# Batch 0 of the second expert layer prepared within the autocorrelation layer

**Trace summary.** One profiled execution on the slowest core, in us unless ns is written; L12 is line 12 of the kernel. 1 busy time (PEld: TensorE's weight loads), 2 busy tenths in 40 slices (PEclk: granted clock), 3 DMA queues, 4 the chain that ended last, 5 costly groups with the idle time before them and its releaser, 6 DMA issues.

```text
span 2919.6 us, 38384 instructions
## 1 busy us (share of the span) xinstructions
PE 2713.5 (93%) x14432; PEld 1347.2 (46%) x14432; DVE 1630.3 (56%) x2990; ACT 1578.2 (54%) x2687; POOL 308.4 (11%) x259
## 2 busy tenths in 40 slices
PE   7999999999799889998899999979989999999986
PEld 3434344343475556776333333357743343434333
DVE  5777778777375554442111221145677777777844
ACT  1677767777401112010677878922237777777762
POOL 2010100100111001111010110021211001010001
PEclk7899989999899988999999999989979999999987
DMA  5423334321200002000834535130042343234200
GB/s 112 68 34 35 57 38 65 46 31 16 88 1 29 1 1 65 1 1 8 141 45 68 67 58 66 13 91 1 3 65 49 43 68 41 30 56 49 32 1 29
DMA packets 68588, 125.13 MB, mean 43 GB/s; under 512 B 20963, under 2 KB 45102, under 8 KB 64950
## 3 DMA queue, kind: packets, MB, share of 16 engines
q1 hardware_dynamic: 67254, 120.25, 26.9%
q10 hardware_dynamic: 1152, 2.44, 0.3%
HBM read 42.11 MB, written 2.10 MB: 15 GB/s over the span
## 4 chain that ended last, share of the span: by engine, by line
PE 80%; DVE 10%; ACT 4%; issue 2%; SPq 2%; DMA 1%; ACTq 0%; POOL 0%; POOLq 0%; DVEq 0%
PE psum L190 53%; PE psum L708 19%; PE psum L1903 6%; DVE mpart L897 5%; ACT probs L775 3%; SPq L1013 1%; PE psum L279 1%; PE psum L718 1%; PE psum L1896 0%; DVE x L1336 0%; SPq L1014 0%; PE psum L727 0%; DVE stats L306 0%; DVE hrow L331 0%; ACTq L1013 0%
## 5 line engine op out<-in xcount | busy, mean ns | idle before, releaser
L775 ACT ACTIVATE probs<-psum 128x512 f32<-128x512 f32 (+3 forms) x2080 | 1279.5, 693 | 384.5 <-PE psum L190 382.7
L897 DVE TENSOR_REDUCE mpart<-psum 128x2 f32<-128x804 f32 x1024 | 976.5, 991 | 316.3 <-PE psum L190 306.7
L708 PE MATMUL psum<-probs,vt 128*17 128x512 f32 (+1 forms) x4992 | 667.9, 610 | 1.4 <-ACT probs L775 1.4
L190 PE MATMUL psum<-qst,kst 50*128 50x512 f32 (+3 forms) x2496 | 608.8, 452 | 12.7 <-ACT probs L775 5.0
L190 PEld LDWEIGHTS psum<-qst,kst 50*128 50x128 f32 (+3 forms) x2496 | 269.6, 185 | 417.0 <-issue 257.3
L190 PE MATMUL psum<-kst,qst 48*128 48x402 f32 x2048 | 417.2, 429 | 47.7 <-DVE mpart L897 45.6
L190 PEld LDWEIGHTS psum<-kst,qst 48*128 48x128 f32 x2048 | 198.8, 196 | 357.2 <-issue 174.7
L190 PE MATMUL psum<-wv,ctxT 128*128 128x256 f32 (+1 forms) x624 | 181.5, 419 | 1.5 <-DVE kp_lo L878 0.5
L190 PE MATMUL psum<-ctxT,wk 128*128 128x512 f32 (+1 forms) x384 | 158.0, 541 | 23.5 <-DMA ctxT<-in_ctxT 22.4
L708 PEld LDWEIGHTS psum<-probs,vt 128*17 128x17 f32 (+1 forms) x4992 | 84.8, 96 | 199.8 <-issue 160.7
L190 PEld LDWEIGHTS psum<-wv,ctxT 128*128 128x128 f32 (+1 forms) x624 | 109.8, 194 | 78.1 <-issue 58.8
(11 more groups left out here) (319 smaller groups left out, 2735.3 us busy)
## 6 DMA issues: line engine op xcount, KB each, us to landing
kst<-kp_hi SPq DMA_DIRECT2D x144, 200.1 KB, 5.9
ctxT<-in_ctxT SPq DMA_DIRECT2D x36, 512.0 KB, 5.3
kst<-kp_lo SPq DMA_DIRECT2D x72, 200.1 KB, 5.4
qst<-qp_hi SPq DMA_DIRECT2D x144, 64.0 KB, 4.6
kst<-kp_hi SPq DMA_DIRECT2D x84, 100.1 KB, 2.9
qst<-qp_lo SPq DMA_DIRECT2D x72, 64.0 KB, 5.1
kst<-kp_lo SPq DMA_DIRECT2D x42, 100.1 KB, 2.9
stage<-in_L_ffn_W SPq DMA_DIRECT2D x16, 256.0 KB, 4.2
```

What stands on the lines that cost most here:

```text
L190: last = e.matmul(dst, lhsT, rhs, start=i == 0, stop=i == len(pairs) - 1)
L708: t = e.matmul(c.bank(self.acc)[32 * h:32 * h + VW, :], self.vt[0:kn, kc, self.head(g, h), :], p[0:kn, h % self.wide, :], start=kc == 0, s ...
L775: e.activation(self.probs[n % slots][0:kn, :, :], c.psum[0:kn, k:k + self.wide, :], ACT.Exp if softmax else ACT.Sigmoid, scale=DH ** -0.5) ...
L897: e.tensor_reduce(self.mpart[:, :, p * (SEQ // P) + qt, i], c.psum[:, k:k + 2, 0:MAX_WIDTH], AX.X, ALU.max).then_inc(c.drained(k), 1)
```

**Timings so far.**

| | us |
|---|---|
| median of 3 runs | 2926.37 (2923.85 to 2928.18) |
| the profiled execution, its own time | 2921.35 |
| its span in the profile | 2919.6 |
| PE (TensorE) busy | 2713.5 (93%) |
| DVE (VectorE) busy | 1630.3 (56%) |
| ACT (ScalarE) busy | 1578.2 (54%) |
| POOL (GpSimd) busy | 308.4 (11%) |
| products of `f1_first` with masked rows (L1903), three groups | 94.7 + 92.2 + 91.8 |

**Computes.**

```python
    x = x + _L1_xattn_ref(_layernorm(x, axis=-1), ctx_1024, ctx_1024, L1_xattn_Wq, ...)   # autocorrelation, 16 heads
    x = x + _L1_ffn_ref(_layernorm(x, axis=-1), L1_ffn_W_router, L1_ffn_W1, L1_ffn_b1, L1_ffn_Wo, L1_ffn_bo, ...)

def _L1_ffn_ref(hidden_states, W_router, W1, b1, Wo, bo, ln_gamma, ln_beta):      # H = 256, I = 1024, E = 4
    x = hidden_states.reshape(-1, H)
    logits = x @ W_router
    expert_idx = jnp.argmax(logits, axis=-1)
    h = jnp.einsum('th,ehi->tei', x, W1) + b1
    h = jax.nn.gelu(h, approximate=False)
    onehot = jax.nn.one_hot(expert_idx, E, dtype=x.dtype)
    intermediate = jnp.einsum('te,tei->ti', onehot, h)
    y = intermediate @ Wo + bo + x
    y = _layer_norm(y, ln_gamma, ln_beta)
```

**Modification.** Phase 3's gates, split rows, masked rows, bias and first weight piece (`w1_first`) get tiles that live through phases 1 to 3. The contexts and rows of phase 2 lie at the address of the masked rows; the expert layer before (phase 1) uses two of the masked slots for its own split rows, and phase 2's integer iota uses the place of the split rows. Phase 2's list now holds `f1_piece` 0 and 1, and batch 0's ready and mask steps, and no longer the norm of batch 2, which phase 3 now does itself ahead of that batch. GpSimd's constants for the gates, and the clearing of the gate tile on VectorE, are done at the start of phase 2. The bodies of the steps are the same; they move into functions that both phases call.

```diff
 class Autocorrelation:
     def work(self, sc, mine):
-        self.ctx = [c.sbuf(sc, "ctx", [P, KC, SEQ]) for _ in range(BATCH)]
-        self.iota_i, self.iota = c.sbuf(sc, "iota_i", [P, SEQ], I32), c.sbuf(sc, "iota", [P, SEQ])
-        self.hrows, self.crows = ([c.sbuf(sc, name, [P, FC, DM]) for _ in range(2)] for name in ("hrows", "crows"))
+        self.ctx, rows = self.following.context, self.following.rows
+
+        self.iota_i, self.iota = self.following.hpair.lo[:, 0, :].bitcast(I32), c.sbuf(sc, "iota", [P, SEQ])
+        self.hrows, self.crows = rows[0:2], rows[2:4]
...
-        for b, at in enumerate((5.0, 5.15, 5.42)):
+        for b, at in enumerate((5.0, 5.15)):
             placed += spread(self.norm.steps(f + 1, b), at, at + 0.3)
+
+        self.following.last_read = ("l1_spec", f, "v", BATCH - 1, 2)
+        placed += zip((4.96, 5.05), self.following.piece_steps(0, 2))
+        placed += spread(self.following.ready_steps(0), 5.31, 5.39) + spread(self.following.mask_steps(0), 5.39, 5.45)
...
     def vector(self, e):
+        self.following.clear(e)
...
+            elif self.following.owns(step):
+                self.following.vector_step(e, step)
...
     def gpsimd(self, e):
+        self.following.prepare(e)
...
 class FeedForward1:
     def place(self, sc):
+        self.gates = Gates(c, sc, self.f, 8, 1)
+        self.hotT = [c.sbuf(sc, "hotT", [8, SEQ], F32R) for _ in range(2)]
+        self.hotb = [c.sbuf(sc, "hotb", [8, SEQ], BF16) for _ in range(2)]
...
+        self.w1_first = c.pair(sc, "w1_first", [P, KC, E1, P])
+        self.hpair = c.pair(sc, "hpair", [P, KC, SEQ])
+
+        with ExitStack() as place:
+            self.context = [c.sbuf(place, "ctx", [P, KC, SEQ]) for _ in range(BATCH)]
+            self.rows = [c.sbuf(place, "rows", [P, FC, DM]) for _ in range(4)]
+        self.masked = c.pair(sc, "masked", [P, E1, KC, SEQ])
...
-        placed = [((-0.45, -0.4, 0.01)[n] if n < 3 else 0.09 * (n - 2), ("f1_piece", f, n)) for n in range(self.PIECES)]
+        placed = [(0.01 if n == 2 else 0.09 * (n - 2), step) for n, step in enumerate(self.piece_steps(2, self.PIECES), 2)]
         for g in range(BATCH):
-            ready = self.norm.steps(f, g) if g in mine else []
-            ready += [("logits", f, g)] + self.gates.largest_steps(g) + [("idle",), ("f1_turn", f, g), ("f1_half", f, g)]
-            placed += spread(ready, g - 0.95, g - 0.35)
-
-            placed += spread([("f1_expert", f, g, ex) for ex in range(E1)], g - 0.25, g - 0.2)
+            if g:
+                placed += spread((self.norm.steps(f, g) if g in mine else []) + self.ready_steps(g), g - 0.95, g - 0.35)
+
+                placed += spread(self.mask_steps(g), g - 0.25, g - 0.2)
...
+    def ready_steps(self, g):
+
+        f = self.f
+        return [("logits", f, g)] + self.gates.largest_steps(g) + [("idle",), ("f1_turn", f, g), ("f1_half", f, g)]
+
+    def mask_steps(self, g):
+        return [("f1_expert", self.f, g, ex) for ex in range(E1)]
+
+    def piece_steps(self, begin, end):
+        return [("f1_piece", self.f, n) for n in range(begin, end)]
...
 class Phases:
+    OWN_NORMS = {0: 0, 3: 2}
...
-                    self.all[f].work(working, range(BATCH) if f == 0 else [BATCH - 1])
+                    self.all[f].work(working, range(self.OWN_NORMS.get(f, BATCH - 1), BATCH))
```

More of the change, by code:

```diff
@@ L1162, with __init__ @@
 class RowPairs:
-    def __init__(self, c, sc, f, norm):
-        self.c, self.f, self.norm = c, f, norm
-        self.slots = [c.pair(sc, "hpair", [P, KC, SEQ]) for _ in range(2)]
+    def __init__(self, c, f, norm, slots):
+        self.c, self.f, self.norm, self.slots = c, f, norm, slots
     def __getitem__(self, g):
@@ L1189, with __init__ @@
 class FeedForward0:
-    def __init__(self, c, norm, f):
-        self.c, self.norm, self.f = c, norm, f
+    def __init__(self, c, norm, f, later):
+        self.c, self.norm, self.f, self.later = c, norm, f, later
     def place(self, sc):
@@ L1214, in work @@
         self.dT = c.sbuf(sc, "dT", [E0, TOK])
-        self.h = RowPairs(c, sc, f, self.norm)
+        self.h = RowPairs(c, f, self.norm, [self.later.masked[:, i, :, :] for i in range(2)])
         self.we = c.pair(sc, "we_pair", [P, KC, E0, DM])
@@ L1375, with __init__ @@
     HALF = NB // 2
-    def __init__(self, c, norm, f):
-        self.c, self.norm, self.f = c, norm, f
+    def __init__(self, c, norm, f, following):
+        self.c, self.norm, self.f, self.following = c, norm, f, following
     def place(self, sc):
@@ L1451, in work @@
             placed += zip(places, [("l1_time", f, b, i) for i in range(KC)] + [("l1_proj", f, b, t0) for t0 in (0, 2)])
-        for b, at in enumerate((5.0, 5.15, 5.42)):
+        for b, at in enumerate((5.0, 5.15)):
             placed += spread(self.norm.steps(f + 1, b), at, at + 0.3)
+        self.following.last_read = ("l1_spec", f, "v", BATCH - 1, 2)
+        placed += zip((4.96, 5.05), self.following.piece_steps(0, 2))
+        placed += spread(self.following.ready_steps(0), 5.31, 5.39) + spread(self.following.mask_steps(0), 5.39, 5.45)
         self.order = in_order(placed)
         ring = Ring(*range(8))
-        banked = ("l1_crow", "l1_dft", "l1_spec", "l1_corr", "l1_kturn", "l1_kspec", "l1_time", "l1_proj", "n_turn")
+        banked = ("l1_crow", "l1_dft", "l1_spec", "l1_corr", "l1_kturn", "l1_kspec", "l1_time", "l1_proj",
+                  "n_turn") + self.following.BANKED
         for step in self.order:
@@ L1544, in tensor @@
                 t.then_inc(c.filled(k), 1)
+            elif self.following.owns(step):
+                self.following.tensor_step(e, step)
             else:
@@ L1596, in scalar @@
                 e.activation(self.turned[b % 2][:, i, :], c.bank(k), ACT.Copy).then_inc(c.drained(k), 1)
+            elif self.following.owns(step):
+                self.following.scalar_step(e, step)
             else:
@@ L1766, in gpsimd @@
                 e.tensor_tensor(c.x[:, ts, :], c.x[:, ts, :], bo, ALU.add).then_inc(c.sem("l1_biased"), 1)
+            elif self.following.owns(step):
+                self.following.gpsimd_step(e, step)
             else:
@@ L1780 @@
     PIECES = 1 + IC
+    BANKED = ("logits", "f1_turn", "f1_expert", "f1_first", "f1_second")
     def __init__(self, c, norm, f):
@@ L1789, in place @@
         self.stage = [c.sbuf(sc, "stage", [P, STAGE]) for _ in range(2)]
+        self.gates = Gates(c, sc, self.f, 8, 1)
+        self.hotT = [c.sbuf(sc, "hotT", [8, SEQ], F32R) for _ in range(2)]
+        self.hotb = [c.sbuf(sc, "hotb", [8, SEQ], BF16) for _ in range(2)]
+        self.pick, self.pickb = c.sbuf(sc, "pick", [8, E1, P]), c.sbuf(sc, "pickb", [8, E1, P], BF16)
+        self.low, self.b1 = c.sbuf(sc, "low", [8, 1]), c.sbuf(sc, "b1", [8, INNER], F32R)
+        self.w1_first = c.pair(sc, "w1_first", [P, KC, E1, P])
[4 more added lines that the diff above has]
+        self.masked = c.pair(sc, "masked", [P, E1, KC, SEQ])
     def load(self, e, first):
@@ L1803, in piece, with w1_of @@
     def piece(self, n):
-        return self.stage[n % 2][:, :].rearrange("p (k e n) -> p k e n", k=KC, n=P), self.w1[:, n - 1]
+        return self.stage[n % 2][:, :].rearrange("p (k e n) -> p k e n", k=KC, n=P), self.w1_of(n - 1)
+    def w1_of(self, i):
+        return self.w1[:, i - 1] if i else self.w1_first[:, :, :, :]
     def load_piece(self, e, n):
@@ L1824, in work @@
         c, f = self.c, self.f
[L1825 to L1830, removed]
+        self.w1 = c.pair(sc, "w1", [P, IC - 1, KC, E1, P])
         self.wo = c.sbuf(sc, "wo", [P, IC, DM])
-        self.hpair = c.pair(sc, "hpair", [P, KC, SEQ])
-        self.masked = c.pair(sc, "masked", [P, E1, KC, SEQ])
         self.inner = c.sbuf(sc, "inner", [P, IC, SEQ])
@@ L1853, in work, with owns @@
         ring = Ring(*range(8))
-        banked = ("logits", "f1_turn", "f1_expert", "f1_first", "f1_second", "n_turn")
         for step in self.order:
-            c.number(step, ring if step[0] in banked else None)
+            c.number(step, ring if step[0] in self.BANKED + ("n_turn",) else None)
+    def ready_steps(self, g):
[5 more added lines that the diff above has]
+        return [("f1_piece", self.f, n) for n in range(begin, end)]
+    def owns(self, step):
+        return step[0] == "logits" or step[0][:3] == "f1_" or step[0][:2] == "g_"
     def made(self, step):
@@ L1864, in seen, with tensor_step @@
         return self.c.filled(k), v
+    def tensor_step(self, e, step):
+        c, f, gates = self.c, self.f, self.gates
+        kind = step[0]
+        if kind in ("f1_expert", "f1_first", "f1_second"):
+            k, v = c.at(step)
+            bank = c.bank(k)
+            if v > 1:
+                e.wait_ge(c.drained(k), v - 1)
+        if kind == "logits":
+            self.wait_weights(e)
+            gates.logits(e, step, self.norm, self.wr)
+        elif kind == "f1_turn":
+            e.wait_ge(c.sem("gates_hot"), c.nth["g_hot", f, step[2]])
```

(239 more changed lines are left out.)

94 lines of the change are left out of this document (removed).

**Estimate beforehand.** TensorE paces the kernel except at one seam, a 30.0 us serial chain. The seam ends 16.2 us earlier, about 2 us are given back, net about 14 us: 2912 us, range 2906 to 2920.

**Effect.** New time over old: 0.9954, so close to no change.

| | before | after |
|---|---|---|
| median of 20 runs each | 2928.9 us (2917.32 to 2942.85) | 2915.55 us (2904.01 to 2924.92) |
| ratio after/before | | 0.9954, 95% interval 0.994 to 0.9968 |
| the two profiled executions, span | 2919.6 us | 2920.0 us |

The kernel is 0.46% faster, 13.4 us. The two profiled executions have nearly the same span, so they must not be compared as wholes: the one of after reaches layer 1 some 7.7 us later, and the layer before that is code that the change leaves alone. The first start of the gate product `wg` tells it (the view of one tile: shortest/median/longest in ns, then first and last start in us), before and then after.

The account below looks back on a forecast made before the run.

Parts of the forecast that it names:

- the seam was bound by waits and not by TensorE: Between autocorrelation and expert layer: a 30.0 us serial chain sets the time, with TensorE busy 3.15 of 5 us at 0.50 clock.
- the norm of batch 2 is 8.0 us of the chain: At the seam: batch 2's norm takes 1081.57 to 1089.60; moving it into the expert layer's first batches removes 8.0 us.
- the masks start 9.9 us after batch 0's rows were transposed: In the seam: hT of batch 0 is there at 1074.9, logits begin near 1075.9, masking starts near 1084.8.
- logits and turn at the full clock: In the seam's chain from logits to first masked product, 12.8 us before: 2 us taken off for these steps.
- eight masked products with two additions take 10.5 us: At the seam's end: eight products, 9.2 us before, with two additions of x at 0.69 us each, end near 1095.3.
- 2 us are given back: Of 16.2 us gained: about 1 us for the norm's transposes, perhaps 1 us for a late second weight piece or phase start.
- 1 us for the norm's transposes: In the expert layer: batch 2's moved norm costs TensorE about 1 us, given back from the seam's gain.
- The other 1 us, for a late second weight piece or the start of the phase: After the seam: perhaps 1 us given back for either of these.
- taking the weight pieces out of the chain saves 1.9 us: In the chain from logits to first masked product: ScalarE's bias and weight pieces, done earlier, take off 1.9 us.
- VectorE ends the seam: At the seam's end: VectorE, not TensorE, sets the end, near 1095.3, 16.2 us earlier than before.
- The strongest way to the other side: In the seam: TensorE waits at turn and picks, clock falls to 0.50, waited steps double: 2929 us; slower given chance 0.03.

**Why the prediction was right, and where its steps missed.**

The forecast was 2912 us, 14 us less, within 2906 to 2920. Measured were 2915.55 us and a difference of 13.4 us, by the interval of the ratio 9.4 to 17.6. The mechanism was as forecast; two sizes in it were not.

**The main cause.** Between the autocorrelation and the expert layer stood one serial chain of 30 us: the norm of batch 2, then batch 0's logits, gates, split rows and masks. TensorE waited for 14.0 of these us, and from 1085 to 1105 us it had 0.50 of its clock. The change takes the norm out of the chain and starts the rest beside the last projections. The stretch from the last product with the delay weights to the expert layer's second product group fell by that from 74.7 to 60.7 us, 14.0 us, and that is the whole gain. Moving the norm of batch 2 alone cut it by 8.8 us (the kernel took 2913.21 us, ratio 0.9964, 0.994 to 0.9988). Everything else of the change without the norm's move cut it by 0.5 us, which is nothing measurable (2928.62 us, ratio 1.0009, 0.9987 to 1.0032). Together they cut 14.0: the norm's move is the larger part and stands by itself, and the early gates with the early weights bring the other 5.2 us only behind it. These 5.2 us rest on one trace of each kernel; the timed runs, with intervals of 4 us and more either way, do not tell the norm's move alone from the whole change. With the norm left in place the masks were ready just as early (57.9 us after the last delay product, against 57.5), and TensorE then stood 10.18 us before the norm's rows.

**That the seam was bound by waits and not by TensorE: right.** TensorE's time without a product in the stretch fell from 19.1 to 9.1 us. Its busy time fell from 55.6 to 51.6 us: eight transposes of the norm, 2.0 us, went to the expert layer, and 2.0 us were saved by a mean granted clock of 0.89 instead of 0.79.

**That the norm of batch 2 is 8.0 us of the chain: right.** With the norm moved alone the logits began 0.8 us after the last addition to x instead of 8.0, and the last mask was ready 62.6 us after the last delay product instead of 71.4. Of these 8.8 us, 1.6 are not the norm but the logits, which ran at the full clock (1.93 us instead of 3.56).

**That the masks start 9.9 us after batch 0's rows were transposed: missed, 12.25 us** (1084.63 to 1096.88). The forecast took the chain's own durations and set nothing between its links. But VectorE walks its list in order: the logits were copied at 1087.35, and the largest gate was looked for only at 1089.79, because an addition to x stood in between whose projection TensorE did after the logits. The timeline of the kernel after shows the wait of 1.66 us and the addition behind it:

```profile
1087.35 0.17 DVE L2016 COPY gate_v<-psum 128x16 f32<-128x16 f32 x1 [0.32 <-PE psum L190]
1089.18 0.69 DVE L1677 TENSOR_TENSOR x<-x,psum 128x512 f32<-128x512 f32 x1 [1.66 <-PE psum L190]
1089.79 0.37 DVE L1108 MAX8 gate_top<-gate_v 128x8 f32<-128x8 f32 x4
```

Those 2.3 us (1087.52 to 1089.79) are the size of the step's error; the smaller differences in it cancel. One of them: the forecast took off 2 us for logits and turn at the full clock, and it was 1.7 us, all of it in the logits, as the turn took 1.03 us before and after. The seam so gained 14.0 us and not the forecast 16.2.

**That eight masked products with two additions take 10.5 us: right**, 1096.88 to 1107.21. One product took 1.21 to 1.22 us. The Trainium skill, page "VectorE: DVE Perf Modes", the section "The TRN2 errata — SBUF-src ops pay a fixed extra latency per instruction", has (N+151)/0.96 ns for an fp32 addition of two tensors, an estimate of 1224 ns for 1024 elements. The trace agrees: the additions of y to x, of that size, took 1225 ns, and the masked products, with one operand in PSUM, 1210 to 1220.

**That 2 us are given back: half missed, it was 0.9.** From the second product group to the layer's last addition took 267.6 us before and 268.5 after, and TensorE's busy time there rose by 0.8 us. The forecast 1 us for the norm's transposes was right: at the same granted clock the kernels with the norm in the expert layer took 0.8 to 0.9 us longer there than those without, in each pair that can be compared. The other 1 us, for a late second weight piece or the start of the phase, did not come: TensorE stood without a product for 7.9 us of that stretch before and for 8.0 after. So the forecast had 2.2 us too much gained and 1.1 us too much given back. The two misses cancelled in part, and to that extent it is luck that the net of 14 us came out so near.

**That taking the weight pieces out of the chain saves 1.9 us: right as a term, but it is not what their early place is worth.** Before, the bias and the first weight piece stood on ScalarE between the turned gates and the split of hT (chain of before); after, the split follows the turned gates at once (timeline of after):

```profile
1096.73 0.95 ACT b L1922
1097.68 0.95 ACT w_hi L1925
1098.62 0.96 ACT hpair_hi L1938
```

```profile
1093.39 1.04 ACT L1977 ACTIVATE hpair_hi<-hT 128x1024 fp32r<-128x1024 f32 x1
```

With the two pieces left in the expert layer and all else as changed, the stretch was 70.9 us: 10.2 of the 14.0 us were lost, and the kernel took 2922.77 us (ratio 1.0003, 0.9978 to 1.0028). Once the masks stand ahead of the phase's start, pieces left in the expert layer are behind it, and TensorE's first product, which needs them, came after 9.03 us without one. The early pieces also keep the first 19 products beside the masks.

**That VectorE ends the seam: right as to the end, but it doesn't follow that the masks had to be early.** With the masks alone put back into the expert layer the stretch was 61.7 us against 60.7, too little to be told from the spread of the traces, and the kernel took 2913.58 us (ratio 0.9969, 0.9945 to 0.9994).

**The strongest way to the other side**, TensorE standing before the turn of the gates and the picks (the products that spread one expert's row mask over all partitions) with its clock down, happened in small: it waited 2.8 and 1.2 us there, and the granted clock was 0.63 and 0.69 from 1090 to 1100, then 1.00 again. Before, it was 0.50 from 1085 to 1105. The mechanism showed its price where the norm stayed in place: after 10.18 us without a product the same 19 products took 6.54 us of the chain instead of 4.77. The Trainium skill, page "TensorE: Matmul & The Clock Gate", the section "What's actually happening", says that the throttled state is the default and activity releases it; the trace of that kernel agrees, with 0.50 granted where TensorE was busy 0.00 of 5 us.

**What to carry to other kernels.**

At a seam between two layers, list each serial chain that the next big product waits for, and find which ends last; moving another one out of the way is worth nothing until that one is gone (0.5 us alone, 5.2 us behind the other). When work is pulled ahead of a barrier between phases, pull its partners along: two small weight splits that took 1.9 us of the old chain cost 10 us when only they stayed behind. Price a moved chain by walking each engine's list in order, with the waits of the steps that stand between its links, and not by the sum of its own durations. And before two stretches of single traces are compared, compare their granted clocks.

**What the runs showed of the hardware that was not expected.**

The same unchanged code differs between executions by as much as the change is worth, and the granted clock differs with it. In the first layer's attention, which no kernel here changes, the two profiled executions before and after had, from 740 to 750 us (after the times: PE busy and products, PEld, DVE, ACT, POOL, then PEclk):

```profile
740.00:750.00 10.00, 10.00 (x62) 2.63 (x61) 0.74 (x3) 7.57 (x16) 0.00 (x0) 0.83 0.00 0
```

```profile
740.00:750.00 10.00, 8.76 (x36) 2.09 (x28) 0.74 (x3) 5.62 (x11) 0.00 (x0) 0.50 0.00 0
```

TensorE was busy 8.76 of 10 us and still had 0.50, so this is not only a matter of stretches in which it stands still. Over the 20 runs of after, the fastest (2904.01 us) had a mean granted clock of 0.950 and the slowest (2924.92 us) 0.941. That the clock is the cause of this spread was not tested.

A second case: the first product group of the autocorrelation took 8.69 us after, where it took 7.11 before, with 0.50 granted at its start. That looked like a price of the constants that the change prepares there. It is not: the same group took 8.80 us in the kernel with the norm alone moved, which does not prepare them there. Over a longer stretch, from the first normed rows of that layer to A (the last product with the delay weights), the two kernels without these constants took 143.0 and 142.4 us, and the four with them 144.8, 143.4, 144.7 and 142.6. The two groups overlap, and a price of about 1 us can neither be read from them nor ruled out.
